# VectorE's FFN rounds issued in halves, a stage's last pairs earlier in the order, first-part tiles loaded by two DMAs

## What was changed

A round of mixing on VectorE (four instructions), the stream sum (four), the branch (four) and the norm's statistics (eight) each become two steps with due times of their own, so that an eviction of `psm` can be emitted between the halves. The last pairs of a stage (cb = 7) are due earlier on TensorE and ScalarE, and the logits step of VectorE's small operations by 2 us. In the first part each tile of `xt` is loaded by two DMAs of half the columns, the first released by ScalarE's first half of the tile that used the buffer, and VectorE's statistics wait for the halves one at a time.

```diff
 def pair_due(st, cb, p):
     if cb == 7:
-        return START[st + 1] + 1.9 + 2.05 * p
+        return START[st + 1] - 0.3 + 0.8 * p
 def pair_logits_due(st, cb, p):
     if cb == 7:
-        return START[st + 1] + 3.9 + 2.05 * p
+        return START[st + 1] + 2.1 + 2.05 * p
 ...
         for u in range(4):
-            steps += [(("streams", u), 4.9)]
-            steps += [(("mix", u, r3), 4.9) for r3 in range(3)] + [(("branch", u), 4.9)]
+            steps += [(("streams", u), 2.2), (("streams2", u), 2.7)]
+            steps += [(("mix", u, r3, half), 2.45) for r3 in range(3) for half in range(2)]
+            steps += [(("branch", u), 2.45), (("branch2", u), 2.45)]
             if q < 2:
-                steps += [(("norm", u), 5.4)]
+                steps += [(("norm", u), 2.4), (("norm2", u), 3.0)]
         clock = max(clock, START[q + 1] + 1.5)
         for name, us in steps:
             if name == "logits":
-                clock = max(clock, START[q + 1] + 8.5)
+                clock = max(clock, START[q + 1] + 6.5)
 ...
             if n >= 3:
+                sp.wait_ge(s_ap, 2 * (n - 2) - 1)
+            sp.dma_start(xt[:, n % 3, 0:2048], src[:, 0:2048]).then_inc(d_x[n % 3], 16)
+            if n >= 3:
                 sp.wait_ge(s_ap, 2 * (n - 2))
-            sp.dma_start(xt[:, n % 3, :], src).then_inc(d_x[n % 3], 16)
+            sp.dma_start(xt[:, n % 3, 2048:4096], src[:, 2048:4096]).then_inc(d_x2[n % 3], 16)
 ...
-        g.wait_ge(d_x[0], 16)
+        g.wait_ge(d_x2[0], 16)
         g.dma_start(wkv_bf[:].rearrange("p c n -> p (c n)"), wkv[:]).then_inc(d_wkv, 16)
 ...
             for g8 in range(8):
+                if g8 == 4:
+                    v.wait_ge(d_x2[n % 3], 16 * (n // 3 + 1))
                 ins = v.bn_stats(bn6[:, n % 2, g8, :], xt[:, n % 3, 512 * g8:512 * (g8 + 1)])
 ...
-        def mix_round(t16, r3):
+        def mix_round(t16, r3, half):
             u = t16 % 4
-            for i in range(4):
+            for i in range(2 * half, 2 * half + 2):
 ...
                     for r3 in range(3):
-                        yield PLAN[(q, ("mix", u, r3))]
-                        mix_round(t16, r3)
+                        for half in range(2):
+                            yield PLAN[(q, ("mix", u, r3, half))]
+                            mix_round(t16, r3, half)
```

More of the change, by code:

```diff
@@ L219, in stream_t_due @@
 def stream_t_due(t16):
-    return PLAN[(t16 // 4, ("streams", t16 % 4), "end")] + 1.3
+    return PLAN[(t16 // 4, ("streams2", t16 % 4), "end")] + 1.3
 def norm_t_due(t8, fg):
     q, u = t8 // 4, t8 % 4
-    end = PLAN[(q, ("norm", u), "end")]
+    end = PLAN[(q, ("norm2", u), "end")]
     if u == 3:
@@ L395, in build_program @@
     d_x = [sem(f"d_x{k}") for k in range(3)]
+    d_x2 = [sem(f"d_x2{k}") for k in range(3)]
     d_cn = sem("d_cn")
@@ L1283, in ffn_side @@
                     if q < 2 and u:
-                        yield PLAN[(q, ("norm", u - 1), "end")] + 0.1
+                        yield PLAN[(q, ("norm2", u - 1), "end")] + 0.1
                         norm_scale(t16 - 1)
@@ L1570, in streams @@
             for n in range(1, 4):
+                if n == 2:
+                    yield PLAN[(t16 // 4, ("streams2", u))]
                 v.wait_ge(s_dv, n_dv[0])
@@ L1597, in mix_branch @@
             for i in range(4):
+                if i == 2:
+                    yield PLAN[(t16 // 4, ("branch2", u))]
                 dst = xbuf[:, out_slot(t16), 1024 * i:1024 * (i + 1)]
@@ L1632, in norm_stats @@
             for g8 in range(8):
+                if g8 == 4:
+                    yield PLAN[(t8 // 4, ("norm2", t8 % 4))]
                 ins = v.bn_stats(bnn[:, g8, :],
@@ L1663, in ffn_side @@
                     yield PLAN[(q, ("streams", u))]
-                    streams(t16)
+                    yield from streams(t16)
                     for r3 in range(3):
-                        yield PLAN[(q, ("mix", u, r3))]
-                        mix_round(t16, r3)
+                        for half in range(2):
+                            yield PLAN[(q, ("mix", u, r3, half))]
+                            mix_round(t16, r3, half)
                     yield PLAN[(q, ("branch", u))]
-                    mix_branch(t16)
+                    yield from mix_branch(t16)
         def norm_side():
@@ L1674, in norm_side @@
                 yield PLAN[(q, ("norm", u))]
-                norm_stats(t8)
-                yield PLAN[(q, ("streams", u + 1), "end")] if u < 3 else \
-                    PLAN[(q, ("norm", u), "end")] + 0.7
+                yield from norm_stats(t8)
+                yield PLAN[(q, ("streams2", u + 1), "end")] if u < 3 else \
+                    PLAN[(q, ("norm2", u), "end")] + 0.7
                 norm_bias(t8)
```

## The computation

```python
# per batch of 4096 rows of 4096 columns, 32 heads of 128, one shared K and V
x = x + attn_a(layernorm(x), Wqkv, Wo)        # causal attention with ALiBi
x = x + ffn(layernorm(x), ...)
x = x + layernorm(x) @ weight.T + bias        # attn_b
x = x + ffn(layernorm(x), ...)

def ffn(x, ...):                              # 4 streams of 1024 columns
    x_norm = x * rsqrt(mean(x * x) + eps)
    H_res = sinkhorn(x_norm @ W_res.T + base) # 4x4 per row, 50 iterations
    H_pre, H_post = softmax(...), softmax(...)
    H_res = (1 - g) * I + g * H_res
    x_pre = einsum('btnc,btn->btc', x_streams, H_pre)
    y = x_pre @ W_branch                      # 1024 x 1024
    return einsum('btij,btjc->btic', H_res, x_streams) + einsum('btc,btn->btnc', y, H_post)
```

## Baseline

| | |
|---|---|
| time, median of 3 (lowest to highest) | 2429.86 us (2422.77 to 2640.24) |
| the profiled execution's own time | 2432.48 us |
| its span on the slowest core (all cores) | 2430.9 us (2413.3 to 2430.9) |
| granted TensorE clock, median of the cores of each die | 0.967 and 0.976 |
| PE busy (matmul) | 2201.6 us, 91% of the span |
| DVE (VectorE) busy | 1583.0 us, 65% |
| ACT (ScalarE) busy | 1174.3 us, 48% |
| chain that ended last, by engine | PE 68%, DVE 15%, DMA 6%, issue 6%, ACT 5% |

### Profiler output for the unedited kernel

How to read it: one execution, slowest core, us unless ns; L and a number is a source line. 1 busy time by engine, 2 the same in 40 slices (tenths; PEclk the granted TensorE clock), 3 DMA queues, 4 the chain that set the end, 5 groups by cost and what they waited for, 6 DMA issues and landing times.

```text
span 2430.9 us, 49206 instructions; the slowest of 8 cores (2413.3 to 2430.9 us)
## 1 busy us (share of the span) xinstructions
PE 2201.6 (91%) x18320; PEld 1321.4 (54%) x18320; DVE 1583.0 (65%) x3072; ACT 1174.3 (48%) x1604; POOL 120.1 (5%) x235
## 2 busy tenths in 40 slices
PE   3788899999999999998999999998999999999649
PEld 3777655667776677766544444444444444444313
DVE  5778545667776777777210068973889638883686
ACT  4888633455665566656322233554235542432332
POOL 0000111111110111000000000000000000000000
PEclk9999999999999999999999999999999999999878
DMA  8997588877779888786767686776758577695403
GB/s 239 293 289 282 145 132 119 125 123 117 120 120 116 113 121 121 122 105 79 243 208 225 208 277 208 247 249 201 248 188 289 203 247 236 189 308 204 156 6 133
DMA packets 87976, 446.99 MB, mean 184 GB/s; under 512 B 10848, under 2 KB 11008, under 8 KB 60160
## 3 DMA queue, kind: packets, MB, share of 16 engines
q0 software_dynamic: 26080, 164.85, 37.1%
q1 hardware_dynamic: 61664, 278.99, 34.9%
HBM read 482.80 MB, written 136.32 MB: 255 GB/s over the span
## 4 chain that ended last, share of the span: by engine, by line
PE 68%; DVE 15%; DMA 6%; issue 6%; ACT 5%; DVEq 0%; ACTq 0%; SPq 0%; POOLq 0%
PE psm L841 30%; PE psq L739 16%; PE pss L764 7%; PE pv L780 6%; DVE bn L1337 4%; PE psD L926 3%; DVE probs L1388 2%; DMA xt<-xk 2%; PE psy L941 2%; DMA xt<-xq 1%; DVE Tb L1528 1%; PE psF L865 1%; DMA wkv_bf<-wkv 1%; ACT ln_bf L1026 1%; DVE ub L1526 1%
## 5 line engine op out<-in xcount | busy, mean ns | idle before, releaser
L841 PE MATMUL psm<-wsl,actT 128*128 128x512 bf16 x4096 | 933.0, 383 | 2.8 <-DMA wsl<-wbt_bf_d 2.8
L1388 DVE TENSOR_TENSOR probs<-pss,mask 128x1024 f32<-128x1024 f32 (+6 forms) x585 | 534.4, 939 | 200.8 <-PE pss L764 175.1
L841 PEld LDWEIGHTS psm<-wsl,actT 128*128 128x128 bf16 x4096 | 392.0, 99 | 459.3 <-issue 31.5
L1074 ACT ACTIVATE probsT<-probs 128x1024 bf16<-128x1024 f32 (+1 forms) x436 | 455.2, 1048 | 382.5 <-DVE probs L1388 377.1
L739 PE MATMUL psq<-lnT_own,wq_bf 128*128 128x512 bf16 x2048 | 510.1, 382 | 8.8 <-issue 4.5
L1401 DVE TENSOR_TENSOR xs<-psm,xs 128x512 f32<-128x512 f32 x128 | 87.7, 687 | 336.6 <-PE psm L841 210.8
L780 PEld LDWEIGHTS pv<-vt,probsT 128*128 128x128 bf16 x3446 | 229.2, 98 | 115.9 <-issue 32.3
L780 PE MATMUL pv<-vt,probsT 128*128 128x129 bf16 x3446 | 270.3, 221 | 23.5 <-issue 10.3
L1090 ACT ACTIVATE xb<-xs,nm 128x512 bf16<-128x512 f32 x128 | 92.5, 723 | 408.4 <-DVE xs L1401 408.4
L764 PE MATMUL pss<-q_bf,kfm 128*128 128x128 bf16 x3446 | 265.7, 220 | 16.7 <-ACT q_bf L1052 7.4
L739 PEld LDWEIGHTS psq<-lnT_own,wq_bf 128*128 128x128 bf16 x2048 | 185.4, 98 | 163.1 <-issue 14.0
(11 more groups left out here) (167 smaller groups left out, 1754.8 us busy)
## 6 DMA issues: line engine op xcount, KB each, us to landing
wsl<-wo_bf_d SPq DMA_DIRECT2D x64, 1024.0 KB, 6.7
wsl<-wbt_bf_d SPq DMA_DIRECT2D x64, 1024.0 KB, 6.9
xt<-xk SPq DMA_DIRECT2D x24, 2048.0 KB, 10.2
wq_bf<-wq POOLq DMA_DIRECT2D x128, 256.0 KB, 7.0
wo_bf_d<-wo POOLq DMA_DIRECT2D x32, 1024.0 KB, 10.4
wbt_bf_d<-wbt POOLq DMA_DIRECT2D x32, 1024.0 KB, 11.1
x_d<-xs SPq DMA_DIRECT2D x128, 256.0 KB, 7.7
xbuf<-x_d POOLq DMA_DIRECT2D x14, 2048.0 KB, 12.2
```

What stands on the lines that cost most here:

```text
L841: ins = pe.matmul(psm[t][:], actT[st % 2][:, f, 128 * t:128 * (t + 1)], wsl[k % 4][:, ff, :], start=(f == 0), stop=(f == NF - 1 and st < 2))
L1074: act.activation(probsT[:, n % 3, 0:w], probs[:, n % 2, 0:w], AF.Exp, scale=SLOPES[h]).then_inc(s_ex, 1)
L1388: ins = v.tensor_tensor(probs[:, n % 2, 128 * pos:128 * (pos + cnt)], pss[n % 2][:, 128 * pos:128 * (pos + cnt)], mask[:, 128 * b:128 * (b ...
```

## Expected

The prediction took TensorE, busy 91% of the span, to bound the kernel. Terms of 13 us (waits), 2 us (pairs and logits) and 3 us (loads) sum to 18 us: 2430 less 18 is 2412 us, range 2396 to 2430.

## Timing with the edit

The kernel now needs 2.5% less time.

| | before | after |
|---|---|---|
| time, median of 5 (lowest) | 2429.86 us (2422.77) | 2366.23 us (2362.23) |
| ratio after to before, 95% interval | | 0.9746 [0.9718, 0.9775] |
| profiled execution, span of its slowest core | 2432.48, 2430.9 us | 2362.53, 2360.6 us |
| PE busy on that core | 2201.6 us | 2178.2 us |

The kernel became 2.5% faster, about 62 us, where 18 us had been forecast. The ratio leaves out two of the five executions before (2525 and 2640 us) and one after (2435 us), in which cores of a die ran at a lower clock.

The account below looks back on a forecast made before the run.

Parts of the forecast that it names:

- TensorE bounds the kernel, so the change can return only idle time, and over 2% is out of reach.: Whole kernel: TensorE busy 91% of the span, every engine's work unchanged; over 2% faster (48 us) out of reach, chance 0.02.
- A half round shortens a wait by at most 2.4 us; I take 13 us for all waits.: Three stages with an FFN beside them: TensorE waits 42.3 us at pairs in 14 places; 13 us taken as gain.
- a bound of 34 us: Upper limit for the half rounds' gain at TensorE's waits in the third part: 14 places times 2.4 us.
- The earlier last pairs and logits count once, 2 us.: Stage ends: chains of small operations start about 2 us sooner, which counts only after the last stage: 2 us.
- a norm's end: Cause the prediction gave for TensorE's longest wait, 6.3 us, as one of the waits with another cause.
- the FFN has slack there: After the first three stages the FFN has slack, so the earlier start counts only after the last: 2 us.
- In the first part the DMA engines are 0.96 busy, so 3 us.: First part: VectorE waited 39.5 us for tiles, but DMA was 0.96 busy at 288 GB/s; 3 us taken for split loads.
- The shifted order makes TensorE wait elsewhere, 2436 us.: Several column blocks of each stage: TensorE reaches pairs and norm transposes before ScalarE has them ready; time 2436 us.

## Looking back

### Why the prediction missed the size

The direction and the place were right, the size was not: 18 us were forecast, and the kernel became about 62 us faster, 2429.86 to 2366.23 us, ratio 0.9746 [0.9718, 0.9775].

**The main cause.** VectorE put a full mixing round of four instructions (4.87 us) just ahead of the last `psm` eviction of a column block, in blocks 4, 5 and 6 of stages 1 and 2 alike, because a tile's FFN and a column block have nearly the same period (by the kernel's own due times 29.9 us of VectorE's steps and four evictions of 0.75 us, against 16 groups of 2.05 us) and the third round came due 0.35 to 0.55 us ahead of that eviction each time. The periods are read from the due times; no run changed them. TensorE waited 3.6 to 4.0 us at each of these six places, and its granted clock was 0.5 (1.2 GHz) behind 44 of these 48 waits on the eight cores. Two parts of the change act on this: rounds in halves, and the logits step due 2 us earlier, which moves the rounds among the evictions. With the halves alone the six waits fell from 23.0 to 9.4 us and the kernel was 1.1% faster; with the logits step alone they fell to 11.7 us and it was 0.8% faster; with the whole change they are gone. Stages 1 and 2 became 22.3 and 19.8 us shorter.

**"TensorE bounds the kernel, so the change can return only idle time, and over 2% is out of reach."** This step failed. It put at nothing what a wait costs behind itself. In the kernel before, the 16 matmuls behind a wait of 4.03 us took 5.30 us, those of the next such group 3.62 us. Over the core medians, 13.7 and 15.4 us of stages 1 and 2 ran at half clock before and none after. Half of these 29.1 us, some 14.5 us, stands in no row of waits. It was shown by filling the six waits with matmuls that add nothing: with the other engines as late as before and 96 matmuls more, half clock in the two stages fell from 29.1 to 3.4 us, the two stages took 12.2 us less, and the kernel 0.34% less (ratio 0.9966 [0.9939, 0.9994]). The Trainium skill, "TensorE: Matmul & The Clock Gate", section "HAM oscillation — how this bites in real kernels", tells of the same loop: waits for data make the gate close, and each group of matmuls behind one starts at half rate, at a penalty of half the slow time. The trace agrees (5.30 against 3.62 us), with waits for ScalarE in the place of the DMA.

**"A half round shortens a wait by at most 2.4 us; I take 13 us for all waits."** The mis-sized term, by what it left out. By itself the half round did just this (4.03 us became 1.71 us), and the waits gave nearly what was taken: with the halves alone the six lost 13.6 us, and TensorE's idle time in stages 1 to 3 fell by 14.8 us (core medians). But that kernel was about 27 us faster, twice the 13 us, as most of the slow clock went too (29.1 to 6.8 us in the two stages, worth 11 us). Taking 13 us out of a bound of 34 us rested on no row, so the nearness of the waits to it is in part luck.

**"The earlier last pairs and logits count once, 2 us."** This failed twice. First, at the ends of stages 0, 1 and 2 TensorE waited 2.8 to 2.9 us for the last pair's `xbT`, and at the end of stage 3 it waited 6.3 us, which the prediction put down to a norm's end; the earlier pairs alone removed the three, cut the fourth to 1.2 us and took 13 us from the time. The argument "the FFN has slack there" looked at VectorE and not at TensorE, whose order holds the pair. Second, the due time of the logits step is not when its logits come: with it 2 us earlier VectorE reads them no sooner (3.9 us behind the stage's last eviction, with and without), but all later rounds take another place among the evictions, and it alone gave 20 us. A head start by itself does not do this: with the pairs earlier and VectorE's order unchanged, the first mixing round also started 2.6 to 4.0 us sooner, and the six waits stayed at 23.0 us.

**"In the first part the DMA engines are 0.96 busy, so 3 us."** Mis-sized as well. With two loads for a tile alone the kernel was about 10 us faster (ratio 0.9959 [0.9943, 0.9976]); the DMA share rose from 0.96 to 1.01 and the rate from 291 to 314 GB/s between 60 and 120 us, and VectorE's wait for tiles fell from 39.5 to 21.1 us on the slowest core, from 35.3 to 24.4 us in the median over the cores. So a busy share of 0.96 left more room than was thought. Whether the earlier release of the first half gave this or VectorE's finer wait was not parted.

**"The shifted order makes TensorE wait elsewhere, 2436 us."** It did so in one stage: with the logits step alone, stage 3 was 3.8 us longer than before (279.4 us), and its time at half clock rose from 3.4 to 11.9 us. With the whole change stage 3 is 4.1 us shorter.

**How the parts add.** Halves 27 us, logits step 20 us, last pairs 13 us and loads 10 us, each alone, make 70 us, and the whole made about 62 us: halves and logits step shorten the same six waits, and those two without the rest were not run together.

### What to carry to other kernels

A wait of a bounding TensorE is not paid by its length alone: look at the time of the matmuls right behind it, and in a stretch that TensorE bounds add half of what is recorded at half clock. Elsewhere that sum does not hold: up to the first `psm` matmul six kernels with the same code there recorded 24 to 39 us at half clock and took 1158.6 to 1161.0 us, with no order between the two. Where two periodic programs share an in-order engine, as rounds and evictions here, compare their periods; if they are nearly equal, one bad alignment repeats in each period, and a shift of a step's due time by a microsecond or two is worth trying beside finer steps. A DMA share a little below 1 (0.96 here) can still leave room that loads in halves use.

### What the runs showed of the hardware

Over the eight cores, the granted clock was 0.5 behind 44 of the 48 waits of TensorE of 3.6 to 4.0 us at the six places, and behind 23 of the 24 waits of 2.8 to 2.9 us at the ends of stages 0 to 2 (14 to 18 of 24 in three other kernels that kept these waits). With the logits step alone three of the six places waited 2.4 us, and 8 of those 24 waits had the half clock behind them; with the halves alone, where the same places waited 1.4 to 1.7 us, none of 48 had, and the 3.4 us that are left in each of stages 1 and 2 stand behind the wait at the end of the stage ahead. Matmuls whose stationary operand is all zeros were enough to keep the clock at 1.00: behind 16 of them and a wait of 0.59 us the next 16 matmuls took 3.62 us. The Trainium skill, "TensorE: Matmul & The Clock Gate", section "What's actually happening", names the two levels, 1.2 and 2.4 GHz; the durations agree (5.30 us of 16 matmuls mostly at the lower one, 3.62 us at the upper). A third value, 0.81, was recorded on four cores of one execution of the kernel before: of two in the first part, for 195 and 199 us, and of two in the last FFN, for 48 and 56 us.
